# Output projection of the attention moved into the first chunk of the feed-forward stage behind it

## The edit

The output projection leaves the attention stage. The FFN stage behind it (fm, fz) gets the attention as `lead`; its chunk 0 has 50 slots instead of 32, the first 32 with half an output tile each (128 tokens by 512 columns). Nine token tiles enter in the same slots, from slot 3 on, each after its output tile has been stored; 14 hidden tiles of the first matmul come in slots 15 to 28, the other 18 in slots 32 to 49. SBUF is laid out anew so that both stages' tiles stand side by side, and the second weights are loaded behind the last output matmul. In every FFN, the first one too: the maximum of the last pair of hidden tiles is taken in halves, and the fold of its two halves comes before it; the four diagonal operations become one and one multiplication goes; the first pair is scaled and rounded in halves; the turn of an entering tile comes at step 10 instead of 8 and its copy at 11 instead of 9, entries start one slot earlier; the running maximum is asked for at the next even hidden tile.

```diff
-    def mm1_at(j, s, nj):
+    def mm1_at(f, j, s):
...
+        if j == 0 and f.lead:
+            return [s - 15] if 15 <= s < 29 else [s - 18] if s >= 32 else []
         if j == 0:
-            return [s] if s < 32 else []
+            return [s]
...
+    def front_at(f, j, s):
+
+        if j == 0 and f.lead:
+            return [(i, st) for i in range(9) for st in (0, 1, 2, 4, 5, 6, 10, 11)
+                    if s == 2 * i + 3 + (st >= 4) + (st >= 8)]
+        first = (0, 6, 14, 20) if j == 0 else (24, 30, 37, 44, 17)
...
+        return [(entered(j) + n, s - at) for n, at in enumerate(sorted(first[:new]))
+                if 0 <= s - at <= 11]
...
+    def slots(f):
+        for j in range(f.nj + 1):
+            for s in range(64 if j else 50 if f.lead else 32):
                 yield j, s
...
+                if self.lead and j == 0 and s < 32 and s % 2:
+                    self.lead.put_out(sy, s // 2)
+                    if s // 2 <= 10:
+                        self.load_x(sy, s // 2)
+                    if s == 31:
+                        self.load_rest(sy)
...
-                    if t % 2 and t >= 3:
-                        self.peak(ve, j, t // 2 - 1)
...
+                    if t % 2 == 0 and t >= 4:
+                        self.peak(ve, j, t // 2 - 2)
+                    if t == 31:
+                        self.peak(ve, j, 14)
...
+                if self.lead and j == 0 and s < 32:
+                    self.lead.out_add(ve, s // 2, s % 2)
+                if j < self.nj and s == (55 if j else self.end0):
                     self.peak(ve, j, 15)
+                    self.peak(ve, j, 16)
...
+            else:
+                a = (k - 15) * 512
+                ve.wait_ge(self.mx, 18 * j + k + 1)
+                ve.tensor_tensor(top[:, 0:512], top[:, 0:512], self.ab[:, a:a + 512],
+                                 ALU.max).then_inc(self.mx, 1)
+            if k == 14:
+                ve.wait_ge(self.mx, 18 * j + 15)
+                ve.tensor_tensor(top[:, 0:512], top[:, 0:512], top[:, 512:1024],
                                  ALU.max).then_inc(self.mx, 1)
...
-            ch.step(ve.tensor_scalar_mul(col(SCR + 36, 4), col(SCR + 32, 4), 127.0))
...
-            for a in range(4):
-                ve.tensor_scalar(self.dgs[:, a * P:(a + 1) * P], ident_f[:], col(SCR + 36 + a),
-                                 None, ALU.mult).then_inc(self.dq, 1)
+            ve.scalar_tensor_tensor(
+                self.dgs[:, 0:512].rearrange("p (a t) -> p a t", a=4),
+                ident_f[:].unsqueeze(1).to_broadcast([P, 4, P]), 127.0,
+                col(SCR + 32, 4).unsqueeze(2).to_broadcast([P, 4, P]), ALU.mult,
+                ALU.mult).then_inc(self.dq, 1)
...
+            if k == 0:
+                for c in range(2):
+                    h = self.hs(c)
+                    ve.tensor_tensor(h, h, psB[:, 1536:2048], ALU.mult).then_inc(self.qm, 1)
+                return
...
+                if self.lead and j == 0 and s < 32:
+                    self.lead.out_half(te, s // 2, s % 2)
+                for i, st in front_at(self, j, s):
+                    if st == 10:
                         self.turn(te, i)
...
+        def out_half(self, te, i, nb):
...
+            if i >= 2:
+                te.wait_ge(self.add, 2 * (i - 2) + nb + 1)
+            o = (i % 2) * D + nb * 512
+            for c in range(KC):
+                ins = te.matmul(psA[:, o:o + 512],
+                                self.ctxT[:, c * SEQ + i * P:c * SEQ + (i + 1) * P],
+                                self.wo[:, c * D + nb * 512:c * D + (nb + 1) * 512],
+                                start=(c == 0), stop=(c == KC - 1))
+            ins.then_inc(self.mo, 1)
...
+        def out_add(self, ve, i, nb):
+            r = self.rx[i % 2]
+            if nb == 0:
                 ve.wait_ge(self.rin[i % 2], 16 * (i // 2 + 1))
                 if self.own:
                     ve.wait_ge(self.bin, 64)
                     ve.tensor_tensor(r[:], r[:], self.boB[:], ALU.add).then_inc(self.pre, 1)
                     ve.wait_ge(self.pre, i + 1)
...
+            ve.wait_ge(self.mo, 2 * i + nb + 1)
+            o = (i % 2) * D + nb * 512
+            rs = r[:, nb * 512:(nb + 1) * 512]
+            ve.tensor_tensor(rs, psA[:, o:o + 512], rs, ALU.add).then_inc(self.add, 1)
```

More of the change, by code:

```diff
@@ L89, in build_program @@
     BASE = pl.at
+    H_AT = BASE + 114176
+    WO_AT = H_AT + 32768
     psA = nc.alloc_psum_tensor("psA", [P, SEQ], F32)
@@ L344, in entered, with __init__ @@
         return TT * (j // 4) + min(4 * (j % 4) + 5, TT)
[L346 to L356, removed]
+    def front_at(f, j, s):
[3 more added lines that the diff above has]
+        first = (0, 6, 14, 20) if j == 0 else (24, 30, 37, 44, 17)
+        new = entered(j + 1) - entered(j) if j + 1 < f.nj else 0
+        return [(entered(j) + n, s - at) for n, at in enumerate(sorted(first[:new]))
[3 more added lines that the diff above has]
+            for s in range(64 if j else 50 if f.lead else 32):
                 yield j, s
     class Ffn:
-        def __init__(self, tag, layers, sems):
+        def __init__(self, tag, layers, sems, lead=None):
+            self.lead, self.end0 = lead, 49 if lead else 31
             self.layers, self.nj, self.nt = layers, 4 * len(layers), TT * len(layers)
@@ L368, in __init__ @@
             self.w2 = p(f"w2{tag}", 32768, F8)
+            self.q = p(f"q{tag}", ST * 512, BF16)
+            self.rx = [p(f"rx{j}{tag}", D) for j in range(2)]
+            self.xqT = p(f"xqT{tag}", KC * 1536, BF16)
             self.w1 = [p(f"w1{j}{tag}", 4096, F8) for j in range(3)]
-            self.xqT = p(f"xqT{tag}", KC * 1536, BF16)
+            self.sA = [p(f"sA0{tag}", 514)]
+            self.halo = p(f"halo{tag}", 2 * ST)
+            self.xq0 = p(f"xq0{tag}", KC, BF16)
+            self.dga = p(f"dga{tag}", P)
+            assert p.at <= H_AT
+            p.at = H_AT
+            self.h = p(f"h{tag}", ST * 512)
+            assert p.at == WO_AT + 4 * KC * D
+            self.sA.append(p(f"sA1{tag}", 514))
             self.alB = p(f"alB{tag}", 1536)
-            self.h = p(f"h{tag}", ST * 512)
-            self.q = p(f"q{tag}", ST * 512, BF16)
-            self.sA = [p(f"sA{j}{tag}", 514) for j in range(2)]
             self.ab = p(f"ab{tag}", 1024)
@@ L406, in sp @@
         def sp(self, sy):
-            for i in range(2):
-                self.load_x(sy, i)
+            if self.lead:
+                self.lead.load_out(sy)
+            else:
+                for i in range(2):
+                    self.load_x(sy, i)
             for n in range(3):
                 self.load_slab(sy, n)
[L411 to L417, removed]
+            if not self.lead:
+                for i in range(2, 7):
+                    self.load_x(sy, i)
+                self.load_rest(sy)
+            for j, s in slots(self):
                 if s == 2 and j >= 2:
@@ L423, in sp @@
                     self.load_w2(sy, j // 4, (41, 49, 57, 63).index(s))
-                for i, st in front_at(j, s, self.nj):
-                    if st == 6 and i + 2 < self.nt:
+                for i, st in front_at(self, j, s):
+                    if st == 6 and i + 2 < self.nt and (j or not self.lead):
                         self.load_x(sy, i + 2)
-                for t in mm1_at(j, s, self.nj):
+                for t in mm1_at(self, j, s):
                     n = 32 * j + t
@@ L433, in sp, with load_rest @@
                 sy.wait_ge(self.rout[k], 8 * self.nt)
+        def load_rest(self, sy):
+            if self.lead:
+                sy.wait_ge(self.lead.mo, 2 * TT)
+            for h in range(4):
+                self.load_w2(sy, 0, h)
+            for t in range(2):
+                if self.lead:
+                    sy.wait_ge(self.lead.rout[t], 16 * 8)
+                self.load_r(sy, t)
         def load_slab(self, sy, n):
@@ L454, in load_x @@
             l, r = i // TT, i % TT
+            if self.lead and l == 0:
+                sy.wait_ge(self.lead.rout[i % 2], 16 * (i // 2 + 1))
             if l:
@@ L481, in dve @@
             self.last = Chain(self.fin)
[L482 to L489, removed]
+            if not self.lead:
+                for i in range(5):
+                    self.moments(ve, i)
+                    if i:
+                        self.limits_x(ve, i - 1)
+                        self.round_x(ve, i - 1)
+                self.limits_x(ve, 4)
+                self.round_x(ve, 4)
+            for j, s in slots(self):
                 if j and s == 0:
@@ L519, in dve @@
                         self.round_x(ve, i)
-                if j < self.nj and s == (55 if j else 31):
+                if self.lead and j == 0 and s < 32:
+                    self.lead.out_add(ve, s // 2, s % 2)
+                if j < self.nj and s == (55 if j else self.end0):
                     self.peak(ve, j, 15)
-                if j < self.nj and s == (60 if j else 31):
```

(133 more changed lines are left out.)

55 lines of the change are left out of this document (17 added, 38 removed).

## What the kernel has to compute

```python
def bit_linear(x, w):      # x to 8 bits by its row maximum, w to -1, 0, 1 by its mean size
    return act_quant(x) @ weight_quant(w).T
def ffn(x, w1, conv_w, conv_b, w2):            # 1024 -> 4096 -> 1024
    h = bit_linear(x, w1)
    h = silu(depthwise_conv1d(h, conv_w, conv_b))   # 3 taps along the tokens
    return bit_linear(h, w2)
def attn(x):               # causal, 16 heads of 64; layer 1 through a latent of 512
    ...
    return concat @ Wo + bo                    # layer 1: y @ Wc_proj
x = x + 0.5 * ffn0(layernorm(x)); x = x + attn0(layernorm(x)); x = x + 0.5 * ffn0(layernorm(x))
x = x + 0.5 * ffn1(layernorm(x)); x = x + attn1(layernorm(x)); x = x + 0.5 * ffn1(layernorm(x))
```

## The kernel as it stood

| | |
|---|---|
| profiled execution, its own time | 5936.01 us |
| span of its slowest core (all: 5922.0 to 5934.5) | 5934.5 us |
| TensorE (PE) busy | 4905.9 us, 83% |
| VectorE (DVE) busy | 3516.1 us, 59% |
| ScalarE (ACT) busy | 2342.4 us, 39% |
| GpSimd (POOL) busy | 594.3 us, 10% |
| chain that ended last | PE 51%, DVE 19%, issue 14%, ACT 9%, DMA 3%, POOL 3% |

### Profiler output for the unedited kernel

How to read it: one execution, slowest core, us unless ns; L and a number is a source line. 1 busy time by engine, 2 the same in 40 slices (tenths; PEclk the granted TensorE clock), 3 DMA queues, 4 the chain that set the end, 5 groups by cost and what they waited for, 6 DMA issues and landing times.

```text
span 5934.5 us, 71162 instructions; the slowest of 8 cores (5922.0 to 5934.5 us)
## 1 busy us (share of the span) xinstructions
PE 4905.9 (83%) x20602; PEld 2075.2 (35%) x20718; DVE 3516.1 (59%) x4717; ACT 2342.4 (39%) x2717; POOL 594.3 (10%) x1840
## 2 busy tenths in 40 slices
PE   0168887999999999994788888969899898966888
PEld 0133434444343343342333433434222222433333
DVE  5588853344555554415888888831566666028885
ACT  4156641343222222203666666531333333015664
POOL 0122202000000000002222222111000000012220
PEclk9989998999999999997899999989999999978999
DMA  8512112242222200323122222120000000131211
GB/s 279 192 47 75 61 57 86 66 133 80 83 72 83 82 19 4 116 75 100 61 74 70 83 93 68 54 99 25 1 1 1 1 1 36 71 110 47 72 64 57
DMA packets 113133, 415.14 MB, mean 70 GB/s; under 512 B 13808, under 2 KB 22512, under 8 KB 102640
## 3 DMA queue, kind: packets, MB, share of 16 engines
q1 hardware_dynamic: 94320, 343.46, 17.6%
q10 hardware_dynamic: 18432, 67.12, 3.8%
HBM read 336.08 MB, written 74.45 MB: 69 GB/s over the span
## 4 chain that ended last, share of the span: by engine, by line
PE 51%; DVE 19%; issue 14%; ACT 9%; DMA 3%; POOL 3%; DVEq 1%; SPq 0%; ACTq 0%; POOLq 0%
PE psB L1340 8%; PE psA L1317 8%; PE psB L1283 8%; PE psA L1203 8%; PE psA L898 5%; PE psB L1277 3%; PE psB L882 3%; DVE rinvA L1612 2%; PE psB L1271 2%; PE psB L1228 2%; PE psB L1295 2%; DVE hfm L600 1%; DVE stats L544 1%; ACT hfm L801 1%; DVE hfm L593 1%
## 5 line engine op out<-in xcount | busy, mean ns | idle before, releaser
L898 PE MATMUL psA<-w2fm,qfm 128*128 128x512 fp8e4 x2048 | 511.0, 395 | 57.2 <-ACT qfm L819 42.1
L1203 PE MATMUL psA<-woA,ctxTA 128*128 128x512 f32 x1024 | 445.4, 598 | 9.1 <-DVE ctxTA L1622 9.1
L1436 ACT ACTIVATE pr1A<-psA,stats 128x1024 f32<-128x1024 f32 (+1 forms) x214 | 211.8, 990 | 479.4 <-PE psA L1317 450.4
L1436 ACT ACTIVATE pr2A<-psA,stats 128x1024 f32<-128x1024 f32 (+1 forms) x212 | 208.7, 985 | 455.7 <-PE psA L1317 441.5
L1436 ACT ACTIVATE pr0A<-psA,stats 128x1024 f32<-128x1024 f32 (+1 forms) x214 | 210.1, 982 | 447.3 <-PE psA L1317 422.0
L801 ACT ACTIVATE hfm<-hfm,convb_sb,convw_sb 128x512 f32<-128x512 f32 x256 | 206.7, 808 | 285.6 <-DVE hfm L600 285.5
L898 PEld LDWEIGHTS psA<-w2fm,qfm 128*128 128x128 bf16 x2048 | 202.6, 101 | 330.1 <-issue 125.9
L1612 DVE RECIPROCAL rinvA<-psB 128x512 f32<-128x512 f32 x64 | 214.9, 3358 | 155.7 <-PE psB L1349 155.7
L1203 PEld LDWEIGHTS psA<-woA,ctxTA 128*128 128x128 f32 x1024 | 196.4, 192 | 258.2 <-issue 258.2
L898 PE MATMUL psA<-w2fa,qfa 128*128 128x512 fp8e4 x1024 | 253.0, 394 | 30.7 <-ACT qfa L819 19.6
L898 PE MATMUL psA<-w2fz,qfz 128*128 128x512 fp8e4 x1024 | 251.3, 393 | 29.3 <-ACT qfz L819 18.5
(11 more groups left out here) (403 smaller groups left out, 9700.1 us busy)
## 6 DMA issues: line engine op xcount, KB each, us to landing
wring<-w2t SPq DMA_DIRECT2D x32, 1024.0 KB, 7.6
tring<-w1t ACTq DMA_DIRECT2D x64, 512.0 KB, 3.6
tring<-w2t ACTq DMA_DIRECT2D x64, 512.0 KB, 3.7
w1f<-w1t SPq DMA_DIRECT2D x16, 1024.0 KB, 10.3
w10fm<-g_w SPq DMA_DIRECT2D x22, 512.0 KB, 3.7
w11fm<-g_w SPq DMA_DIRECT2D x21, 512.0 KB, 4.0
w12fm<-g_w SPq DMA_DIRECT2D x21, 512.0 KB, 3.7
g_w<-tout SPq DMA_DIRECT2D x64, 128.0 KB, 1.8
```

The source lines that it names most:

```text
L898: ins = te.matmul(psA[:, k * D + nb * 512:k * D + (nb + 1) * 512], self.q[:, c * 512 + (2 * half + k) * P:c * 512 + (2 * half + k + 1) * P ...
L1203: ins = te.matmul(psA[:, o:o + 512], self.ctxT[:, c * SEQ + i * P:c * SEQ + (i + 1) * P], self.wo[:, c * D + nb * 512:c * D + (nb + 1) * 512],
L1436: se.activation(to, frm, AF.Exp, bias=col(NEGM + pair % 2), scale=0.125).then_inc(self.ex, 1)
```

## Measured

Change in run time: -4.2%.

The changed kernel takes 5683.09, 5686.36 and 5700.18 us where the one before takes 5937.84 (median of 4); the ratio is 0.9582, with a 95% interval of 0.9562 to 0.9603, or some 248 us less. In some executions of either kernel one die ran at a lower granted clock and the time was some per cent longer; these are left out, and for the experiments the fastest time is given and the trace is read on a core that kept the clock in the stretches shown.

What follows compares the result with a forecast made beforehand. TensorE was taken to bind under the output matmuls, VectorE and handovers in the first chunk behind. Twice 64 us for the overlapped stretches (128) and about 40 at later chunk boundaries came off, giving 5770 us, between 5715 and 5830.

Steps and rivals of the forecast that it cites:

- the two overlapped stretches: Attention output to first spread, middle and last FFN: 414 us falls to about 350, 64 us each, 128 together.
- the chunk boundaries: Between later FFN chunks: shorter TensorE waits, only some 3 us for each of 13 later chunks, about 40.
- What bounds: Attention output into FFN: one engine after the other binds; TensorE under output, then entry without large matmul, 62 us.
- what remains behind the output: First chunk behind attention: 18 hidden tiles run alone, 56 us by VectorE's busy time per tile, 72 by old pace.
- its sum of 321 to 337 up to 350: Each overlapped stretch: 321 to 337 us, about 350 with start barrier, closing chain and late-entering tiles.
- 265 us in the sum: TensorE under the output: 223 us output matmuls, 34 for 14 hidden tiles, about 8 for turns.
- the three named: TensorE's waits between later middle-FFN chunks, all to shorten: first rounded values 38.2 us, folded maximum 28.7, entering-tile buffer 22.8.
- The way to the other side: Overlapped stretches: entry waits on GpSimd hold back output additions, 425 us twice, boundaries give nothing, 5960 us; slower 0.03.

## Looking back

### Why the prediction got the direction and fell short by a third

The forecast was 5770 us, between 5715 and 5830, from 128 us for the two overlapped stretches and 40 for the chunk boundaries. The kernel takes 5683 to 5700, by the ratio some 248 less.

**The cause.** The entry of the nine token tiles, a chain of loads, normalisation, rounding and turns over all engines, stood behind each attention with TensorE nearly idle, and now runs under the output matmuls. Moving it back out step by step from the changed kernel, the stretch from the first output matmul to the first spread of scales in the middle stage goes as follows (with nothing under the output the two stages are still one, and the smaller edits stand):

| under the output matmuls | stretch, us | step |
|---|---|---|
| entry of nine tiles, 14 hidden tiles (changed kernel) | 313.2 | |
| entry of nine tiles | 318.6 | 5.4 |
| entry of five tiles | 343.0 | 24.4 |
| nothing | 403.2 | 60.2 |
| nothing, the smaller edits undone, the stages apart with a barrier between (kernel before) | 413.8 | 10.6 |

and in the last stage nearly the same: 312.7, 319.0, 344.1, 403.9, 411.3. Its first output matmul and first spread, before and after:

```profile
5041.20 222.50 PE psA L1203 x512
L918 PE MATMUL psB<-topfz,ones_f x32: 273/275/554, 5452.5 to 5854.0; 128*128 128x128 f32 x32
...
4894.05 43.76 PE psA L1273 x96
L986 PE MATMUL psB<-topfz,ones_f x32: 273/275/553, 5206.7 to 5602.8; 128*128 128x128 f32 x32
```

That is 84.6 and 84.9 us for the entry, 170 of the 248. With the overlap alone, all smaller edits undone, the kernel takes 5746.15 us, 188 less than 5933.84; with nothing under the output and the smaller edits kept 5865.67, 68 less.

**What bounds, right.** That TensorE binds under the output while the others idle, and the entry binds behind it with no large matmul, was read rightly: before, TensorE works 222.94 of 223.00 us under the output and then 7.73 of the 62.30 in which the first five tiles enter:

```profile
2682.80:2745.10 62.30, 7.73 (x50) 6.42 (x51) 20.84 (x47) 18.98 (x35) 9.96 (x41) 0.54 0.28 86
```

After, it works 255.79 of 255.80 us with entry and 14 hidden tiles under the output. The Trainium skill, in "Perfetto Trace Analysis", section "Optimization Strategy", says that where the most-contended engine changes over time, interleaving the regimes may help. The trace agrees.

**The step that failed: what remains behind the output.** The prediction put the 18 tiles left at 56 us by VectorE's busy time per tile of the old first chunk and at 72 by that chunk's pace, and rounded its sum of 321 to 337 up to 350 for a barrier, the closing chain (from the last hidden tile over the last maxima to the spread) and late entries. They took 44.4 us, 2.47 each. The old rates were not rates of a hidden tile: the stretch of 127.9 us over 32 held the entry of four more tiles and some 14 us of closing chain, and VectorE's 99.57 us held some 16 of work for those four. With all 32 tiles behind the output and no entry among them a tile cost 2.4 us; with these four entering among them it cost 3.2 again, and 24.4 us of the stretch came back. The prediction counted the four under the output and still paid for them behind it. That, the chain paid twice (12.9 us after, and a share of it already in the old pace) and margin for late entries that never came (TensorE had no gap) are 28 of the 37 us a stage between 350 and 313: behind the output it had 85 us where 57.4 were measured. The two stretches gave 199 us where 128 were forecast, which is 71 of the some 80 us that the whole forecast lacked.

**A smaller term.** The rest, 9 us a stage, lies under the output: 265 us in the sum, 255.8 measured. The 14 tiles were put at 34 us from 78.62 busy us over 32, a figure that holds the turns of four tiles too and was taken at a granted clock of 0.82. Under the output the clock was 0.99 and one tile's matmuls took 1.73 us, 24 for 14. The granted clock was 0.54, near the lower of its levels, 1.2 GHz, while entry left TensorE busy 7.73 of 62.30 us, and 0.99, the upper one, 2.4 GHz, under the unbroken output. The Trainium skill, in "TensorE: Matmul & The Clock Gate", section "What's actually happening", says that activity releases a throttle between 1.2 and 2.4 GHz. The trace agrees. The clock was not varied alone, so its share of these 9 us stays open. In the step of 24.4 us it is small: when the entry of four tiles was put back among the 32 hidden tiles, the clock there fell from 0.95 to 0.88, and TensorE's busy time rose by 8.8 us (65.19 to 73.97), some 3 to 4 of it the four turns, so at most some 5 of the 24.4 are the clock's.

**What lies under the output.** The prediction named the hidden tiles beside the entry as if both paid. With all 32 behind the output and the entry still under it, the stretch was only 5.4 and 6.3 us longer: a tile takes TensorE's own time in either place (the output got 25.8 us shorter without the 14, what lies behind it 31.2 longer), and hiding it saves only the waits for VectorE between tiles.

**The boundaries: the sum about right, the shares wrong.** 40 us were forecast for the 13 later chunks of all stages, 3 each, as VectorE is nearly as busy as TensorE. They gave 35: 18.0 in the seven of the middle stage, 11.1 and 5.4 in the three of the first and of the last. The first stage's first chunk, which was not counted, gave 8.7 more. That the sum came out is in part luck, as the waits did not fall as forecast. Of the three named, that for entering tiles vanished, and its place was taken by waits for VectorE to empty the buffers of the first matmul: with only the turns put back, 33.5 us of waits returned and 30 others left, and the seven chunks grew by 4.5 us. The wait at the folded maximum went from 28.7 us to 20.4, not away: in four of the chunks the copy of an entering tile's scales now comes last there. The wait for the first rounded values stayed at 37.4 of 38.2 us. With only the later maxima put back the seven chunks took 969.0 us, as in the changed kernel, and each overlapped stretch some 3 us more. Some 13 of the 18 us are left for the shorter chain, by elimination.

**The way to the other side** was entry that holds back the output additions, as VectorE takes its work in order. It did not happen: VectorE had 107.55 us of work in 255.80, and in that stretch TensorE never waited for an output addition; its one wait there is 4.9 us for the barrier at the start.

### What to carry to other kernels

When work is moved out of a stretch, price what stays by what is left of it, not by the old pace: take the moved work and the closing chain out of the old stretch first. Put under a saturated engine the latency chains that leave it idle, before the work it would itself do later: here the entry was worth 85 us a stage, the 14 hidden tiles 6. Where two engines are both more than 80% busy, as in the later chunks here, a wait taken away may come back as a wait for the other engine, so read the stretch and not the wait.

### What the hardware showed that was not expected

A 512 KB load of first weights took 19.03 us on the chain, instead of a median of 4.2: it was issued behind four loads of 1 MB of second weights and two of 512 KB that are needed later. TensorE waited 2.50 us for it in the middle stage and 0.5 in the last. And float32 output matmuls between the 8-bit and bfloat16 ones cost nothing extra: 16 instructions between others took 6.87 us, the same 0.43 us each as in an unbroken run of 64 (27.47 us).
